# Maxima of the float attention carried by DMA instead of transposes; the first token product in two halves

### What is the reference?

```python
tokens = einsum('npi,di->npd', patches, W_map) + b_map        # (n, 196, 192), i = 768
tokens = concatenate([cls, tokens], 1) + positional_embeddings
x = (tokens - mean) / sqrt(var + eps) * ln_w + ln_b           # mean, var over the image
q, k, v = per head: x @ Wq + bq, x @ Wk + bk, x @ Wv + bv
att = softmax(q @ k.T / 4)                                    # (n, 12, 197, 197)
h = tokens + att @ v
h = concatenate([cls_tok, h], 1)                              # 198 rows
h = h + fixed_point_attention(layernorm(h))
h = h + two_of_eight_experts(layernorm(h))
```

### What does the change do?

The maxima are written once, rounded, by the reduction (nm is of the rounded type), and two DMAs per pair of heads carry them from 99 partitions to one row of stA each, partition 32 and 96; the rounding into two parts, the transposes and the copies go. The columns of xTA, stA and zA hold the rows of the image interleaved by tile, so that each partition of nm gives two neighbouring values. Only one row of ones is placed in k. For the first image the token product takes chunks 0 to 2 of both tiles, then 3 to 5, in one double bank. The scheduler's durations and priorities are new, and so is the order of all steps.

```diff
-        add(f"load.x{k}", "SP", (600, 3800), f"load.high{k}-{D_XT} load.low{k}-{D_XT} setup.addends@1 setup.rest@2")
+        add(f"load.x{k}", "SP", (600, 3800), f"load.high{k}-{D_XT} load.low{k}-{D_XT} {'setup.x1@first' if k else ''} setup.addends@1 setup.rest@2")
         either(f"load.high{k}", {"ACT": (585, 690), "DVE": (680, 770)}, f"load.x{k} embed.ptok1-1")
         either(f"load.low{k}", {"POOL": (1320, 1360), "DVE": (690, 780)}, f"load.high{k}")
 
-    add("embed.ptok0", "PE", (1770, 1858), "load.low0 load.low1 setup.low_map0 setup.low_map1", "G", "embed.tok")
-    add("embed.ptok1", "PE", (1770, 1858), "embed.ptok0")
+    add("embed.ptok0", "PE", (1770, 1858), "load.low0 setup.low_map0 load.low1@1", "G", "embed.tok")
+    add("embed.ptok1", "PE", (1770, 1858), "load.low1 setup.low_map1 embed.ptok0")
...
             add(f"soft.pmx{p}", "PE", (266, 444), f"soft.k{g}", "S", f"soft.mx{p}")
-            add(f"soft.mx{p}", "DVE", (890, 982), f"soft.pmx{p} " + (f"soft.n2_{g - 2}" if g >= 2 else f"soft.n2_{g + 1}-1"))
-        either(f"soft.n1_{g}", {"DVE": (80, 187), "ACT": (114, 226)}, f"soft.mx{2 * g} soft.mx{2 * g + 1} "
-            + (f"soft.pnm{g - 2}" if g >= 2 else f"soft.pnm{g + 1}-1"))
-        add(f"soft.n2_{g}", "DVE", (88, 178), f"soft.n1_{g}")
-        add(f"soft.pnm{g}", "PE", (310, 550), f"soft.n2_{g}", "G", f"soft.nmb{g}")
-        either(f"soft.nma{g}", {"DVE": (480, 575), "ACT": (397, 502)}, f"soft.pnm{g}")
-        either(f"soft.nmb{g}", {"DVE": (490, 587), "ACT": (397, 502)}, f"soft.nma{g}")
+            add(f"soft.mx{p}", "DVE", (890, 982), f"soft.pmx{p} move.max{p}-{D_MAX}")
+            add(f"move.max{p}", "SP", (900, 3600), f"soft.mx{p}")
         for p in (2 * g, 2 * g + 1):
-            add(f"soft.psc{p}", "PE", (262, 444), f"soft.nmb{g}", "S", f"soft.p{p}")
+            add(f"soft.psc{p}", "PE", (262, 444), f"move.max{p}", "S", f"soft.p{p}")
             zed = f"soft.pz{(p - 4) // 2}" if p >= 4 else f"soft.pz{(p + 2) // 2}-1"
             add(f"soft.p{p}", "ACT", (711, 840), f"soft.psc{p} {zed} setup.low_map0 setup.low_map1 setup.bias1_b")
...
     WAKE = {"PE": 50, "ACT": 25, "DVE": 25, "POOL": 67, "SP": 60, "DMA": 0}
+    BEGIN = {"POOL": 8450.0}
     FILLER, KEPT_FREE, FILLED = 170.0, 100.0, 1.0
-    SWITCH, STAY, LEAN = 95.0, 2160.17, {"DVE": 44.13}
-    STAGGER, WINDOW = 29671.43, 100.0
-
...
         stA = sb("stA", [128, GROUPS, 2, 2, ROWS], F32R)
-        nm = sb("nm", [T, 2, 2, 2, 2])
-        nms = sb("nms", [T, 2, 2, 2, 2, PART])
+        nm = sb("nm", [T, D_MAX, PAIRS, 2, 2], F32R)
...
-            def maxima_high(self, i, g):
-                for p in (2 * g, 2 * g + 1):
-                    self.wait(f"soft.mx{p}", i)
-                if g >= 2:
-
-                    self.wait(f"soft.pnm{g - 2}", i)
-                elif i:
-                    self.wait(f"soft.pnm{g + 1}", i - 1)
-                if i == 0 and g == 0:
-                    self.engine.wait_ge(consts_made, CONSTS)
-                whole, high, _ = maxima_parts(i, g)
-                self.copy(high.bitcast(F32R), whole).then_inc(engine_done[self.key]["soft"], 1)
-
-            def maxima_stacked(self, i, g, head):
-                self.wait(f"soft.pnm{g}", i)
-                if head:
-                    self.wait(f"soft.nma{g}", i)
-                rows = slice(head * PART + MAX_HIGH, head * PART + MAX_LOW + 1)
-                self.copy(stA[rows, g, 0].rearrange("p n r -> p (n r)"), bank(f"soft.pnm{g}", i)[rows, 0:2 * ROWS])\
-                    .then_inc(engine_done[self.key]["soft"], 1)
 
...
+            def maxima_to_rows(i, p):
+
+                sp.wait_ge(*done(f"soft.mx{p}", i))
+                for h in (0, 1):
+                    row = h * PART + MAX_ROW
+                    sp.dma_start(stA[row:row + 1, p // 2, 0, p % 2, :].bitcast(F32),
+                                 nm[:, i % D_MAX, p, h, :].bitcast(F32)).then_inc(maxima_moved[i % D_MAX][p], 16)
...
-            def three_passes(dst, x_high, x_low, w_high, w_low, rows, columns, chunks=2):
-
-                for c in range(chunks):
-                    mm(dst, x_high[:, c, rows], w_high[:, c, columns], start=(c == 0), stop=False)
-                    mm(dst, x_high[:, c, rows], w_low[:, c, columns], start=False, stop=False)
-                    last = mm(dst, x_low[:, c, rows], w_high[:, c, columns], start=False, stop=(c == chunks - 1))
-                return last
-
             def tile_rows(t):
                 return slice(t * T, (t + 1) * T)
 
-            def tokens(i, t):
-                for k in (0, 1):
-                    pe.wait_ge(*done(f"load.low{k}", i))
-                g = bank("embed.ptok0", i) if t else vacant("embed.ptok0", i)
-                three_passes(g[0:T, t * W:(t + 1) * W], XT_high, XT_low, W_map_high,
-                             W_map_low, tile_rows(t), slice(0, W), KC).then_inc(pe_done["embed"], 1)
+            def soft_rows(t):
+
+                return slice(t, ROWS, 2)
+
+            def three_passes(dst, rows, chunks, last_chunk=KC - 1):
+
+                for c in chunks:
+                    mm(dst, XT_high[:, c, rows], W_map_high[:, c], start=(c == 0), stop=False)
+                    mm(dst, XT_high[:, c, rows], W_map_low[:, c], start=False, stop=False)
+                    last = mm(dst, XT_low[:, c, rows], W_map_high[:, c], start=False, stop=(c == last_chunk))
+                return last
+
+            def tokens(i, k):
+
+                pe.wait_ge(*done(f"load.low{k}", i))
+                g = bank("embed.ptok0", i) if k else vacant("embed.ptok0", i)
+                if i == 0:
+                    for t in (0, 1):
+                        last = three_passes(g[0:T, t, 0:W], tile_rows(t), range(3 * k, 3 * k + 3))
+                else:
+                    pe.wait_ge(*done("load.low1", i))
+                    last = three_passes(g[0:T, k * W:(k + 1) * W], tile_rows(k), range(KC))
+                last.then_inc(pe_done["embed"], 1)
 
             def embed_turned(i, k):
                 pe.wait_ge(*done("embed.xn", i))
                 b = vacant(f"embed.pxT{k}", i)
                 for n, g in enumerate((2,) if k else (0, 1)):
                     for t in (0, 1):
-                        o = n * ROWS + t * T
+
                         src = xp[i % D_XP][:, t, 4 * g:4 * g + 4, :].rearrange("r h e -> r (h e)")
-                        last = flip(b[:, o:o + T], src, ident[0:T, 0:T])
+                        last = flip(b[:, n * ROWS + t:(n + 1) * ROWS:2], src, ident[0:T, 0:T])
                 last.then_inc(pe_done["embed"], 1)
...
-                        last = mm(s[0:T, h, t * ROWS:(t + 1) * ROWS], stA[rows, g, 0, pair, tile_rows(t)],
+                        last = mm(s[0:T, h, t * ROWS:(t + 1) * ROWS], stA[rows, g, 0, pair, soft_rows(t)],
                                   stA[rows, g, 1, pair, :], start=True, stop=True)
                 last.then_inc(pe_done["soft"], 1)
 
-            def maxima_turned(i, g):
-                pe.wait_ge(*done(f"soft.n2_{g}", i))
-                b = vacant(f"soft.pnm{g}", i)
-                for pair in (0, 1):
-                    for t in (0, 1):
-                        o = pair * ROWS + t * T
-                        src = nms[:, (GROUPS * i + g) % 2, pair, t].rearrange("r h e -> r (h e)")[:, 0:PART + MAX_LOW + 1]
-                        last = flip(b[0:PART + MAX_LOW + 1, o:o + T], src, ident[0:T, 0:T])
-                last.then_inc(pe_done["soft"], 1)
-
...
             def scores_soft(i, p):
 
                 g, pair = p // 2, p % 2
-                pe.wait_ge(*done(f"soft.nma{g}", i))
-                pe.wait_ge(*done(f"soft.nmb{g}", i))
+                pe.wait_ge(*maxima_placed(i, p))
                 s = vacant(f"soft.psc{p}", i)
                 for t in (0, 1):
                     for h in (0, 1):
                         rows = slice(h * PART, (h + 1) * PART)
-                        last = mm(s[0:T, h, t * ROWS:(t + 1) * ROWS], stA[rows, g, 1, pair, tile_rows(t)],
+                        last = mm(s[0:T, h, t * ROWS:(t + 1) * ROWS], stA[rows, g, 1, pair, soft_rows(t)],
                                   stA[rows, g, 0, pair, :], start=True, stop=True)
                 last.then_inc(pe_done["soft"], 1)
...
-                v.scalar_tensor_tensor(tok[:, d].rearrange("p t d -> p (t d)"), bank("embed.ptok0", i)[0:T, 0:2 * W],
-                                       0.0, addend[:].rearrange("p t d -> p (t d)"), ALU.add, ALU.add,
+                made = bank("embed.ptok0", i)
+                made = made[0:T, 0:2 * W].rearrange("p (t d) -> p t d", t=2) if i else made[0:T, :, 0:W]
+                v.scalar_tensor_tensor(tok[:, d], made, 0.0, addend[:], ALU.add, ALU.add,
...
             def row_maxima(i, p):
 
-                g, pair = p // 2, p % 2
                 dve.wait_ge(*done(f"soft.pmx{p}", i))
-                if g >= 2 or i:
-
-                    dve.wait_ge(*(done(f"soft.n2_{g - 2}", i) if g >= 2 else done(f"soft.n2_{g + 1}", i - 1)))
```

(101 more changed lines are left out.)

### Where does the old version spend its time?

One profiled execution on the slowest core, in us unless ns is written; L12 is line 12 of the kernel. 1 busy time (PEld: TensorE's weight loads), 2 busy tenths in 40 slices (PEclk: granted clock), 3 DMA queues, 4 the chain that ended last, 5 costly groups with the idle time before them and its releaser, 6 DMA issues.

```text
span 324.6 us, 8553 instructions; the slowest of 8 cores (316.6 to 324.6 us)
## 1 busy us (share of the span) xinstructions
PE 303.3 (93%) x3016; PEld 247.4 (76%) x3016; DVE 261.4 (81%) x665; ACT 195.7 (60%) x381; POOL 76.7 (24%) x126
## 2 busy tenths in 40 slices
PE   8898996999999989999899799999899899999995
PEld 8896864778878867787588587677677678789895
DVE  3449899459888896788899999888977669788897
ACT  2159678628588778788954875668786372640200
POOL 7532540004432050220401431112401003001210
PEclk9999859559999999999999999999999999999999
DMA  7938320000546223220330004303442244101000
GB/s 176 288 102 260 82 78 0 2 0 8 108 64 126 45 36 39 50 48 22 47 80 9 3 2 58 67 12 37 83 58 54 50 56 94 45 3 39 6 27 29
DMA packets 29028, 19.41 MB, mean 60 GB/s; under 512 B 21787, under 2 KB 25975, under 8 KB 28987
## 3 DMA queue, kind: packets, MB, share of 16 engines
q1 hardware_dynamic: 28987, 18.87, 28.2%
HBM read 13.99 MB, written 3.65 MB: 54 GB/s over the span
## 4 chain that ended last, share of the span: by engine, by line
PE 53%; DVE 17%; issue 12%; ACT 7%; DMA 6%; SPq 3%; POOL 1%; DVEq 0%; ACTq 0%; POOLq 0%
PE G L1216 9%; PE S L1116 4%; PE G L1042 3%; DVE acc L1703 3%; PE G L1246 3%; PE S L1205 3%; PE S L1194 3%; PE S L1237 3%; PE G L1279 3%; DVE nm L1512 3%; PE S L1171 2%; DMA XT<-x_dram 2%; PE G L1054 2%; DVE stA L1499 2%; PE G L1092 2%
## 5 line engine op out<-in xcount | busy, mean ns | idle before, releaser
L1512 DVE TENSOR_REDUCE nm<-S 99x4 f32<-99x788 f32 x48 | 45.9, 972 | 4.4 <-PE S L1171 4.2
L1305 ACT ACTIVATE S<-S 99x792 int16<-99x792 f32 x48 | 39.3, 831 | 12.6 <-PE S L1205 12.3
L1344 ACT ACTIVATE PA<-S 99x792 f32<-99x792 f32 x48 | 38.7, 830 | 6.8 <-PE S L1194 5.9
L1499 DVE SCALAR_TENSOR_TENSOR stA<-hiA,Wa,S 128x396 fp32r<-128x396 f32 x48 | 29.3, 621 | 6.1 <-ACT hiA L1305 5.5
L1703 DVE SCALAR_TENSOR_TENSOR acc<-G,gate,acc 128x192 f32<-128x192 f32 x71 | 29.0, 415 | 4.1 <-PE G L1096 2.4
L1279 PE MATMUL G<-ones 99*99 99x99 f32 x242 | 30.2, 281 | 1.1 <-POOL ones L1789 1.1
L660 DVE CAST SB<-S 99x792 f32<-99x792 int16 x41 | 24.4, 599 | 7.5 <-ACT S L1305 3.4
L1279 PEld LDWEIGHTS G<-ones 99*99 99x99 f32 x242 | 27.2, 192 | 3.3 <-POOL ones L1789 1.1
L1054 PE MATMUL G<-W_map_high,XT_high 128*99 128x192 f32 x96 | 26.3, 274 | 1.4 <-DVE XT_low L663 1.4
L1216 PE MATMUL G<-PA,xp 99*32 99x198 f32 x384 | 24.5, 372 | 0.9 <-DVE negmean L1468 0.6
L1055 PE MATMUL G<-W_map_low,XT_high 128*99 128x192 f32 x96 | 25.1, 261 | 0.0
(11 more groups left out here) (210 smaller groups left out, 767.5 us busy)
## 6 DMA issues: line engine op xcount, KB each, us to landing
stB<-heads_scratch SPq DMA_DIRECT2D x128, 37.1 KB, 2.1
XT<-x_dram SPq DMA_DIRECT2D x16, 294.0 KB, 3.6
heads_scratch<-parts SPq DMA_DIRECT2D x16, 148.5 KB, 6.0
SB<-w_e_dram SPq DMA_DIRECT2D x1, 1536.0 KB
out_dram<-acc SPq DMA_DIRECT2D x6, 192.0 KB, 2.0
PA<-wmap_dram SPq DMA_DIRECT2D x2, 288.0 KB, 4.6
PA<-w_b_dram SPq DMA_DIRECT2D x1, 576.0 KB
rows<-H SPq DMA_DIRECT2D x4, 74.2 KB
```

The costliest lines, as they stand in the source:

```text
L1305: return nc.scalar.activation(dst, src, ACT.Copy, scale=scale)
L1344: nc.scalar.activation(PA[0:T, (PAIRS * i + p) % D_PARTS].rearrange("p h c r -> p h (c r)"), bank(f"soft.psc{p}", i)[0:T, :, 0:2 * ROWS], ...
L1499: v.scalar_tensor_tensor(stA[:, g, s], hiA[:, (GROUPS * i + g) % D_HIGH, :, columns], low_rows[:, s:s + 1], bank(f"soft.pqk{g}", i)[:, :, ...
L1512: v.tensor_reduce(nm[:, (GROUPS * i + g) % 2, pair], scores[:, :, :, 1:], AX.X, ALU.max, negate=True)\
```

### What were the times without the change?

| | before |
|---|---|
| median of three runs | 329.63 us (328.17 to 338.62) |
| profiled execution, its own time | 326.39 us |
| span of its slowest core | 324.6 us |
| granted clock, mean of each core | 0.952 to 0.977 |
| PE / DVE / ACT / POOL busy | 93% / 81% / 60% / 24% |
| chain that ended last | PE 53%, DVE 17%, issue 12%, ACT 7%, DMA 6%, SPq 3% |
| fillers, L1279, PE | 242 into G, 30.2 us modelled, 24 into S, 3.2 us |

### What was expected?

The prediction took TensorE, busy 93% of the span, to set the pace in the float attention. Sum: 329.6 - 8.2 (transposes) - 1.5 (token product) + 2.5 (DMAs) = 322.4 us, 8 times in 10 between 314 and 331 us.

### Faster or slower?

Run time went up by 0.96%.

The changed kernel took 331.68 us (median of seven runs, 331.23 to 333.39) against 328.17 us of the kernel before, run beside it. The ratio is 1.0096, with a 95% interval of 1.0070 to 1.0123: slower by 1%, where 322.4 us was forecast.

A forecast was written before the change was run, and what follows sets the result against it.

The forecast's parts named there:

- The transposes give back 8.2 us of TensorE: Float attention: removing the 96 transposes of the maxima, at 85 ns each, gives back 8.2 us of TensorE.
- The DMAs cost 2.5 us, since other images fill their latency: Maxima's way to the stacked row: a DMA lands in about 2.1 us against 1.7 before; mostly filled, 2.5 us given back.
- The clock can take or give 5 us by the new order: New schedule moves the stretch of 32 to 73 us, where granted clock fell to 0.5; 5 us either way.
- The token product in halves gives 1.5 us: At the start, half the token product may precede the second half of x, worth about 1.5 of its 3.4 us.
- VectorE and ScalarE are relieved: ScalarE loses 17.7 us of copies, VectorE 6.9 of copies and 5.1 of low parts; this should keep TensorE fed.
- The strongest way to a slower kernel: Small DMAs queue behind the heads' transfers; 48 pairs hold TensorE 0.4 us each, 19.2 us, ending at 339 us.
- The interleaved columns: The interleaved columns were said to cost nothing that the prediction could read.

### Why was the prediction wrong?

The main cause of the measured outcome is the small DMAs that carry the maxima. With all 96 left out, and the order of steps kept, the kernel took 321.3 us, a ratio of 0.9775 to the kernel before, where the changed kernel stood at 1.0096. That is 10.5 us. The second cause is the token product begun early, 3.6 us. Together they outweigh what the change takes off TensorE.

- *The transposes give back 8.2 us of TensorE.* This fits what was measured, though no run puts the transposes back alone. Counted as span x granted clock, which is the span at the full clock, the mean core fell from 307.7 to 301.9 us with the DMAs and to 299.8 us without them, by 7.9 us; the new order and four filler products fewer are in that too.
- *The DMAs cost 2.5 us, since other images fill their latency.* This step failed; it measured 10.5 us. The prediction priced a DMA at the 2.1 us from issue to landing of a larger one and compared that with 1.7 us of transposes and copies. In its sum it left out the time on the queue. One of these DMAs, 99 pieces of 8 bytes, holds SyncE's queue for 0.76 us, and a pair needs two, while VectorE finishes maxima 0.9 us apart. So the pairs line up, and the way from reduction to landing was 4.05 us in the median and 9.45 at most. With one DMA a pair it was 2.16 us, and the kernel took 322.4 us, a ratio of 0.9859. With all DMAs issued into a tile that nobody reads, and no wait of TensorE for them, it took 321.6 us (0.9815), so it is TensorE's wait and not the load on the queue that costs. The Trainium skill says in DMA: Bandwidth & Descriptors, "Issuing engines are not separate DMA queues", that the time a sequencer takes to initiate a DMA "is usually small relative to the DMA itself". Here the measurement differs: 0.76 us against 1.30 us from there to the landing, and it decided the outcome.
- *The clock can take or give 5 us by the new order.* Its size was underrated, and its cause was elsewhere. The part of the span that the half clock adds, span x (1 - granted clock), rose by 6.7 us in the mean core, from 15.7 to 22.4 us (by 10.0 us in the two profiled executions). With the DMAs left out and the new order kept it was 16.7 us. What went with them is above all a stretch of half clock on all eight cores that begins between 78 and 85 us; the stretch of 32 to 73 us, on which the forecast looked, stayed in much the same place. On the slowest core TensorE stood 0.83 us for ScalarE and 0.57 us for a maximum just ahead of that stretch, and 1.33 us for a maximum at 109.8 us, 1.9 us ahead of the lower level, 1.2 GHz, from 112 to 122 us. The waits named for the DMAs are only 5.1 us on the weight loads and 2.8 us on the products of the slowest core, and the two overlap. The stops are short; the slow stretches behind them are long.
- *More streaming would have kept the clock and the time*, a theory formed on the traces, fell too. Filler products put ahead of the second products brought the mean clock from 0.931 to 0.966, and the kernel still took 333.2 us: 14 us of fillers for 11 us of clock. The Trainium skill, in TensorE: Matmul & The Clock Gate, "Terms", reckons the penalty as the throttled time x (1 - K/N), half of it here. By that count the penalty fell by 11.3 us, and the time did not fall: it is no sum that fillers pay out. The fillers also removed the half clock after 78 us, which the DMAs had brought, and still gained nothing.
- *The token product in halves gives 1.5 us.* This failed in its sign. With the first half made to wait again the kernel took 327.8 us (0.9987), 3.6 us less. The product did begin earlier, at 10.4 us and not 11.35, but the next of TensorE's steps, which places weights, waited 1.16 us for GpSimd, and the sums over the rows began at 15.52 us either way. On that core 6.8 us at the half clock followed, and span x (1 - clock) in the mean core was 22.4 us with the early half and 20.2 without. That the clock carries the cost is argued: all eight cores stop at that place, for 0.5 to 2.0 us, and four kept their clock.
- *VectorE and ScalarE are relieved.* They were: 261.4 to 240.3 and 195.7 to 189.7 us busy on the slowest cores. No run shows what that was worth by itself.
- *The strongest way to a slower kernel* named the right mechanism, small DMAs queueing on the one queue and holding TensorE. It priced them at 19.2 us; the runs give 10.5.

The 8.2 us rest on 85 ns for a transpose, and that was read from a row that shows six transposes of x and not of maxima, since both go through one line of the kernel. That the price holds is luck. The maxima's own, on TensorE's timeline in the kernel before:

```profile
104.63 0.55 PE L1042 MATMUL G<-ident,nms 99*98 99x99 f32 x4
107.80 0.50 PE L1042 MATMUL G<-ident,nms 99*98 99x99 f32 x4
```

The last of each four takes about 0.25 us, which leaves 0.08 to 0.10 us for each of the three ahead of it.

The interleaved columns were put at nothing, and no large cost of them shows. With the DMAs left out a product of scores took 257 ns in the median on the slowest core (255 to 257 ns in the kernel before), and its weight load 167 ns against 162; on 384 loads that is an estimated 1.9 us if none of it is hidden.

With the measured terms the sum would be 328.2 - 8.2 + 10.5 + 3.6 = 334.1 us, 2.4 us over the 331.7 measured. The forecast also started from 329.6 us, where the kernel before took 328.2 us beside the changed one.

Left open: what the new order of steps is worth by itself. The order was kept in every run and never run with the old way of the maxima. That leaving out the DMAs and undoing the early half together would give both gains, about 317 us, is argued from the two runs and was not tried.

### What carries over to other kernels?

Price a DMA that stands in a chain of steps by three times, not one: how long its issue holds the queue, how long until it has landed, and how fast its producer delivers. If the issues of one item take longer than the producer's step, the items line up, and the median landing time of other DMAs says little. Before starting a step earlier, look at what its successor on the same engine waits for: here the time gained became a stop, and the kernel was 3.6 us slower for it.

### What did the runs show of the hardware?

- The issue of a DMA from 99 partitions, 8 bytes each, into one row took 0.76 us of SyncE's queue, and 1.30 us more until it landed. Those into stB, 37.1 KB each, took 0.43 us to issue in the same trace: fewer bytes did not mean a shorter issue.
- 96 such DMAs, 9,504 pieces, cost no measurable time where nobody waited for them (0.9815 against 0.9775 without them, within the intervals).
- On the slowest core stops of 0.6 to 1.3 us of TensorE were followed by 6.8 to 10.3 us at the half clock; other cores kept the clock after a stop of 0.99 us at the same place. With 192 more recorded fillers the mean granted clock rose from 0.931 to 0.966, without a gain in time.
